# A cross-attention kernel on eight cores: a projection in three rounded passes, paired reciprocals, a rounded gate bias, and seven of 28 tiles normalised by ScalarE

## The chip, the cores and the metric

The kernel runs on all eight cores of one Trainium2 chip. Each core works on its own four of 32 batch entries and nothing passes between cores. The time is the device time of the slowest core, in microseconds (us).

## The reference, cut to what matters

```python
# layer 0, x: (32, 56, 256), memory: (32, 1500, 128)
mp = memory @ W_mem.T
ctx = softmax(x @ mp.T / 16) @ mp
gate = sigmoid(concat(x, ctx) @ W_gate.T + b_gate)
x = rmsnorm(x + gate * ctx) * norm_w
# layer 1, 16 heads of 64
q, k, v = layernorm(x) @ Wq / 8, memory @ Wk, memory @ Wv
attn = softmax(where(mask, q @ k.T, -3.4e38)) @ v     # per head
x = x + tanh(attn_gate) * (attn @ Wo)
x = x + tanh(ff_gate) * (gelu(layernorm(x) @ W1) @ W2)
```

The mask of these inputs leaves only the last 375 of the 1500 keys attended in layer 1. The kernel tests this at run time (`is_general`) and takes the short path (`fast`) where it holds.

## The kernel before, in words

A core holds four batch entries `b`, as two halves `h` of two entries. Layer 0 takes a half at a time: scores (L1237), exponential, transposes (L1244), contexts (L1265), then the gate: `gate_rows` (L1271), `gate_bias` (L1279), `gate_z`, `gate_m`, and the row statistics, `hat`, and the transposed normalised rows (`rows1` L1304, `rows_in` L490 on ScalarE and L870 on VectorE). For each half the queries are then projected (L1308) and multiplied into the key weights (`absorb` L1321), so that keys are never formed.

Layer 1 works on 28 tiles, seven for each entry (16 heads times 56 rows are 896 rows, 128 to a tile). A tile `n` goes: three TensorE matmuls on rounded operands (`score_tile` L1335), mask and row maximum on VectorE (`masked` L881), exponential with row sum on ScalarE (`exp_tile` L508), reciprocal and scaling on VectorE (`reciprocal` L892, `normalise` L896), three transposes on TensorE (`probs_T` L1348), the rounded half copied by ScalarE (`probs_hi` L514), the remainder by VectorE (`probs_lo` L901). Two or three tiles make a group, which TensorE multiplies with the memory (`attend` L1361, nine matmuls) and ScalarE copies out (`outputs_in` L522). When a half is done come `values` (L1377), `attention_out` (L1392, the product with `Wo`, in four parts of two head pairs), `residual` and `hat2` on VectorE, `rows2`, the first feed-forward product `hidden` (L1407), Gelu, and `feed_forward_out` (L1419).

A product of rounded operands is one pass: the type `f32r` is a rounded float32, and an exact value is kept as a rounded part "hi" and the remainder "lo". Score, attend and feed_forward_out are written as hi*hi + hi*lo + lo*hi in `f32r`. `attention_out` and `gate_bias` are plain float32 products, which the trace shows as two matmul records each.

Every engine has one in-order queue, and the order of the calls in each engine's `fast` (ScalarE L606, VectorE L1000, TensorE L1497) is written out by hand, as is the part ahead of it. Engines meet only by semaphores: each step waits for counts and adds one at its end. The buffers that couple them around the change: eight slots of `sc` (RING) for the tiles' probabilities, three PSUM banks for the transposes (TB), one PSUM bank (OB) for the outputs of attend, so that `attend(u)` waits until `outputs_in(u-1)` has emptied it, two PSUM banks for the scores. SyncE issues the loads in order; `w2` waits for both `context_lo` of GpSimd and `wo` for the last `contexts0(1, 2)` (L287 to L292).

```python
def attention_out(h, part):
    pe.wait_ge(wo_in, 16)
    pe.wait_ge(a_v, 2 * h + part // 2 + 1)
    ...
        ins = mm(ps[:, ATTB[h], 0:D], vT[:, h, j].rearrange("p j s -> p (j s)"), wo[:, j, :],
                 start=(j == 0), stop=(j == HP - 1))
```

Of the kernel before, what the change touches and what calls it, by code (L numbers as in the profile page):

```python
# [8 lines left out]
SP = 64  # L9


def xattn_kernel(nc, xt_wmem, gate_w, gate_x, rows, bias_row, ctxt_in, nat_in_d, ctx_in, mask, mask_tail, wq_in_d, wkt_in_d, wv_in_d, wo_in_d, w1_in_d,
# [28 lines left out]
    RING = 8  # L41
    WARM = 9
# [4 lines left out]
    with ExitStack() as stack:  # L47
# [8 lines left out]
        def sem(name):  # L56
# [27 lines left out]
        bgate = sb("bgate", [128, D])  # L84


        late = lent("late", [128, 3, FT, D], f32r)
        w2_hi, wo_hi, wo_lo = late[:, 0], late[:, 1], late[:, 2]
# [25 lines left out]
        x1 = sb("x1", [128, HALVES, D])  # L114
        x2 = sb("x2", [128, HALVES, D])
        zx = x2[:, 1, :]
        yd = sb("yd", [128, HALVES, D])
# [8 lines left out]
        v_hi, v_lo = v_parts[:, 0], v_parts[:, 1]  # L126
        q_lo = sb("q_lo", [128, NB, NQ], f32r)
        vT = sb("vT", [128, HALVES, HP, J, SP])
# [4 lines left out]

        ident = sb("ident", [128, 128])
        first = sb("first", [128, 128])
# [10 lines left out]
        one4 = sb("one4", [NB, 1])  # L146
# [13 lines left out]
        flags = sb("flags", [NB, 1])  # L160
# [51 lines left out]
            sem(n) for n in ("v_u2", "p_r3", "v_hat2", "pe_hatT2", "v_ffT", "a_ffT")]  # L212
        pe_h, a_gelu, pe_y, v_out = [sem(n) for n in ("pe_h", "a_gelu", "pe_y", "v_out")]
        a_hhi, v_hlo, a_w2hi, v_w2lo = [sem(n) for n in ("a_hhi", "v_hlo", "a_w2hi", "v_w2lo")]
        p_hpad = sem("p_hpad")
# [34 lines left out]
        def _(sp):  # L250
# [23 lines left out]
            sp.wait_ge(p_step, 3)  # L274
            load(bgate[0:1, :], bias_row, bias_in)
# [26 lines left out]
        def _(pool):  # L302
# [6 lines left out]
            g.memset(first[:, :], 0.0).then_inc(p_step, 1)  # L309
            g.memset(bgate[:, :], 0.0).then_inc(p_step, 1)  # L310
            pool.wait_ge(p_step, 2)
            g.memset(first[0:1, :], 1.0)
            g.memset(one4[:, :], 1.0).then_inc(p_const, 1)
            g.memset(vT[:, :, :, :, S:SP], 0.0).then_inc(p_pad, 1)
# [21 lines left out]
            def hidden_pads(attended, count):  # L336
                pool.wait_ge(attended, count)
                g.memset(h_hi[:, :, :, :, S:SP].bitcast(fp32), 0.0)
                g.memset(h_lo[:, :, :, :, S:SP].bitcast(fp32), 0.0).then_inc(p_hpad, 1)

# [40 lines left out]
            values_lo(0)  # L381
            stats(0)
            row_scale(0)
            norm_scale(0)
            mask_bias(0)
            context_lo(0)
            context_lo(1)
            mask_bias(1)
            mask_bias(2)
            general = is_general(nc.gpsimd)  # L390
            with pool.If(general == 0):
                values_lo(1)
                mask_bias(3)
                stats(1)
                norm_scale(1)
                row_scale(1)
                stats2(0)
                hidden_pads(pe_o, len(GROUPS))
                stats2(1)
            with pool.Else():  # L400
                mask_bias(3)
                pool.wait_ge(pe_s0[1], 3)
                pool.wait_ge(p_mask, NB)
                general_inputs()
                hidden_pads(a_o, TILES)
                stats2(1)

        @block.scalar
        def _(act):
# [103 lines left out]

            def probs_hi(n):  # L514
# [13 lines left out]
            def values_in(h, k):  # L528
# [3 lines left out]
                    vT[:, h, 4 * k:4 * k + 4, :, 0:S],  # L532
# [8 lines left out]
            def hidden_in(h, k):  # L541
# [4 lines left out]
                    ACT.Gelu).then_inc(a_gelu, 1)  # L546

# [26 lines left out]
            def general_path():  # L574
# [10 lines left out]
                for k in range(2):  # L585
                    for r in range(2):
                        queries_hi(1, k, r)
                values_in(0, 0)
# [17 lines left out]
            def fast():  # L606
                values_hi(1)
# [3 lines left out]
                exp_tile(3)  # L611
                probs_hi(0)
                probs_hi(1)
                exp_tile(4)
                exp_tile(5)
# [15 lines left out]
                probs_hi(7)  # L631
                exp_tile(10)
                exp_tile(11)
                exp_tile(12)
                exp_tile(13)
                queries_in(1, 0)
                outputs_in(2)
                queries_in(1, 1)
                probs_hi(8)
                probs_hi(9)  # L640
                queries_hi(1, 0, 0)
                probs_hi(10)
                queries_hi(1, 0, 1)
                gates_tanh()
                probs_hi(11)
                outputs_in(3)
                probs_hi(12)
                probs_hi(13)
                queries_hi(1, 1, 0)
                queries_hi(1, 1, 1)  # L650
                rms(1)
                outputs_in(4)
                exp_tile(14)
                exp_tile(15)
                outputs_in(5)
                exp_tile(16)
                exp_tile(17)
                exp_tile(18)
                values_in(0, 0)
                second_hi(0)  # L660
                probs_hi(14)
                probs_hi(15)
                probs_hi(16)
                exp_tile(19)
                exp_tile(20)
                exp_tile(21)
                exp_tile(22)
                outputs_in(6)
                probs_hi(17)
                probs_hi(18)  # L670
                values_in(0, 1)
                probs_hi(19)
                exp_tile(23)
                exp_tile(24)
                probs_hi(20)
                exp_tile(25)
# [3 lines left out]
                probs_hi(23)  # L680
                outputs_in(8)
                exp_tile(26)
                probs_hi(24)
                probs_hi(25)
                exp_tile(27)
                second_hi(1)
                outputs_in(9)
                probs_hi(26)
                second_hi(2)
# [10 lines left out]
                hidden_in(0, 1)  # L700
                hidden_in(1, 0)
                hidden_hi(0, 1)
                hidden_hi(1, 0)
                hidden_in(1, 1)
# [4 lines left out]
            exp0(0, 0)  # L709
            context_in(1, 0)  # L710
            exp0(0, 1)
            exp0(0, 2)
            weights0()
            values_hi(0)
            gate_weights_in()
            gate(0)
            squares(0)
            rows_in(0)
            context_hi(0)
# [11 lines left out]
            context_hi(1)  # L731
# [7 lines left out]
        def _(dve):  # L739
# [8 lines left out]
            def find_general():  # L748
# [6 lines left out]
                v.tensor_tensor(flags[:, :], any_s[:, 0:1], any_s[:, 1:2], ALU.max).then_inc(v_flag, 1)  # L755
# [24 lines left out]
            def gate_weights_in():  # L780
                dve.wait_ge(pe_wz, 1)
                v.tensor_copy(wz[:, :], ps[:, 7, 0:D]).then_inc(v_wz, 1)

# [108 lines left out]
            def reciprocal(n):  # L892
                dve.wait_ge(a_exp, n + 1)
                v.reciprocal(rsum[:, n:n + 1], sums[:, n:n + 1]).then_inc(v_rs, 1)

            def normalise(n):  # L896
                p = sc[:, n % RING, :]
                dve.wait_ge(v_rs, n + 1)
                v.tensor_scalar(p, p, rsum[:, n:n + 1], None, ALU.mult).then_inc(v_prob, 1)  # L899

            def probs_lo(n):  # L901
# [4 lines left out]
                                ALU.subtract).then_inc(v_pT, 1)  # L906

# [59 lines left out]
            def general_path():  # L967
# [13 lines left out]
                for k in range(2):  # L981
                    for r in range(2):
                        queries_lo(1, k, r)
                residual(0)
# [3 lines left out]
                for k in range(4):  # L988
                    second_lo(k)
                residual(1)  # L990
# [9 lines left out]
            def fast():  # L1000
                queries_lo(0, 1, 1)
                masked(0)
                masked(1)
                probs0_in(1, 2)
                reciprocal(0)
                masked(2)
                masked(3)
                reciprocal(1)
                normalise(0)
                reciprocal(2)  # L1010
                normalise(1)
                normalise(2)
                reciprocal(3)
                masked(4)
                normalise(3)
                probs_lo(0)
                probs_lo(1)
                contexts0_in()
                reciprocal(4)
                masked(5)  # L1020
                normalise(4)
                contexts0_T_in(1)
                masked(6)
                masked(7)
                probs_lo(2)
                reciprocal(5)
                reciprocal(6)
                gate_sum()
                probs_lo(3)
                normalise(5)  # L1030
                gated(1)
                normalise(6)
                fused(1)
                probs_lo(4)
                scaled(1)
                masked(8)
                probs_lo(5)
                probs_lo(6)
                spread(1)
                reciprocal(7)  # L1040
                variance(1)
                masked(9)
                normalise(7)
# [3 lines left out]
                reciprocal(8)  # L1047
                masked(11)
                masked(12)
                reciprocal(9)  # L1050
                masked(13)
                reciprocal(10)
                reciprocal(11)
                normalise(8)
                probs_lo(7)
                reciprocal(12)
                normalise(9)
                reciprocal(13)
                normalise(10)
                normalise(11)  # L1060
                probs_lo(8)
                probs_lo(9)
                normalise(12)
                normalise(13)
                queries_lo(1, 0, 0)
                queries_lo(1, 0, 1)
                probs_lo(10)
                probs_lo(11)
                probs_lo(12)
                probs_lo(13)  # L1070
                masked(14)
                queries_lo(1, 1, 0)
                queries_lo(1, 1, 1)
                masked(15)
                masked(16)
                masked(17)
                masked(18)
                reciprocal(14)
                reciprocal(15)
# [653 lines left out]
```

## Time and profile before

| what | us |
|---|---|
| median of three runs | 114.55 (113.66 to 114.84) |
| the profiled execution, device time | 114.25 |
| its span on the slowest core (core 4) | 112.4 |
| the spans of the eight cores | 111.0 to 112.4 |
| granted TensorE clock, mean of a core | 0.995 to 1.000 of 2.4 GHz |

The span runs from the first to the last instruction of a core; 1.85 us of the device time lie outside it. All rows below are of core 4. An engine's queue is strictly in order, so a row's start is also the earliest at which all later calls of its engine can start.

### The profile page before, as it was taken

What the parts mean: (1) busy time and instruction counts of PE and PEld (TensorE: products, weight loads), DVE (VectorE), ACT (ScalarE), POOL (GpSimd) and SP (SyncE); (2) the same over time, 40 slices, a digit from 0 to 9 for tenths busy, and PEclk for the clock granted to TensorE, in tenths of its full rate; (3) what the DMA queues carried; (4) which work ended last, traced back from release to release, by engine and by line L of the source; (5) the groups of instructions that cost most, each with busy time, mean ns of one, the idle gap of its engine ahead of it and who ended that gap; (6) DMA issues with size and microseconds to landing.
All of it is one profiled execution on the core that took longest, in us unless ns stands there. A gap on an engine that the chain in (4) does not pass through costs nothing.

```text
span 112.4 us, 2408 instructions; the slowest of 8 cores (111.0 to 112.4 us)
## 1 busy us (share of the span) xinstructions
PE 105.7 (94%) x838; PEld 93.9 (83%) x838; DVE 73.9 (66%) x222; ACT 64.0 (57%) x162; POOL 20.2 (18%) x32
## 2 busy tenths in 40 slices
PE   6947999999999999999999999999999999999980
PEld 6945578645998888998999998999999988999970
DVE  0073677287059999997669688898996555751610
ACT  5001652115889757595876689698887675155400
POOL 5000006032913996023000000000000030200000
PEclk9999999999999999999999999999999999999999
DMA  3898999999700086500007300000000000000011
GB/s 89 220 288 296 332 287 339 320 347 343 288 35 6 0 289 242 222 0 0 0 0 248 131 0 3 0 6 0 0 0 3 0 6 0 0 3 6 3 55 50
DMA packets 3338, 12.52 MB, mean 111 GB/s; under 512 B 373, under 2 KB 762, under 8 KB 2938
## 3 DMA queue, kind: packets, MB, share of 16 engines
q1 hardware_dynamic: 3322, 12.32, 32.9%
q8 instruction: 8, 0.13, 0.5%
q14 instruction: 8, 0.07, 0.2%
HBM read 12.06 MB, written 0.26 MB: 110 GB/s over the span
## 4 chain that ended last, share of the span: by engine, by line
PE 88%; DMA 7%; issue 1%; SPq 1%; DVE 0%; ACT 0%; ACTq 0%
PE ps L1357 9%; PE ps L1316 7%; DMA ctxT<-in_ctxt 7%; PE ps L1414 6%; PE ps L1398 6%; PE ps L1265 5%; PE ps L1344 5%; PE ps L1237 5%; PE ps L1372 5%; PE ps L1374 4%; PE ps L1373 4%; PE ps L1346 4%; PE ps L1345 4%; PE ps L1330 4%; PE ps L1388 3%; PE ps L1244 3%
## 5 line engine op out<-in xcount | busy, mean ns | idle before, releaser
L511 ACT ACTIVATE ctxT<-ctxT,cmin 128x375 f32<-128x375 f32 x28 | 16.9, 606 | 3.4 <-DVE cmin L888 3.3
L905 DVE TENSOR_TENSOR pT_lo<-ps,pT_hi 125x384 fp32r<-125x384 f32 x28 | 14.6, 550 | 4.6 <-ACT pT_hi L520 4.4
L888 DVE CUSTOM_DVE_ANT_0 ctxT<-ps,mbias 128x375 f32<-128x375 f32 x28 | 14.9, 542 | 2.1 <-issue 1.6
L520 ACT ACTIVATE pT_hi<-ps 125x384 fp32r<-125x384 f32 x28 | 12.8, 491 | 3.7 <-PE ps L1357 3.7
L1357 PE MATMUL ps<-ident,ctxT 128*125 128x128 f32 x84 | 12.1, 276 | 0.0
L1357 PEld LDWEIGHTS ps<-ident,ctxT 128*125 128x125 f32 x84 | 11.2, 187 | 0.4
L1372 PE MATMUL ps<-pT_hi,cn_hi 125*128 125x256 f32 (+1 forms) x36 | 11.5, 319 | 0.1
L899 DVE TENSOR_SCALAR ctxT<-ctxT,rsum 128x375 f32<-128x375 f32 x28 | 11.3, 430 | 0.0
L1344 PE MATMUL ps<-cT_hi,q_hi 128*128 128x376 f32 x28 | 10.8, 386 | 0.0
L1374 PE MATMUL ps<-pT_hi,cn_lo 125*128 125x256 f32 (+1 forms) x36 | 10.8, 300 | 0.0
L1373 PE MATMUL ps<-pT_lo,cn_hi 125*128 125x256 f32 (+1 forms) x36 | 10.8, 300 | 0.0
L357 POOL TENSOR_TENSOR small<-small,neg_half 128x1 f32<-128x1 f32 x2 | 1.5, 740 | 45.1 <-DVE small L917 45.1
L1346 PE MATMUL ps<-cT_hi,q_lo 128*128 128x376 f32 x28 | 9.3, 334 | 0.0
L1345 PE MATMUL ps<-cT_lo,q_hi 128*128 128x376 f32 x28 | 9.3, 333 | 0.0
L1316 PEld LDWEIGHTS ps<-lnT,wq 128*128 128x128 f32 x64 | 7.4, 192 | 0.7 <-issue 0.6
L1316 PE MATMUL ps<-lnT,wq 128*128 128x112 f32 x64 | 7.7, 276 | 0.3 <-ACT lnT L487 0.3
L1237 PE MATMUL ps<-ctxT,q0T 128*64 128x500 f32 x24 | 5.9, 598 | 2.0 <-DMA ctxT<-in_ctxt 2.0
L1398 PE MATMUL ps<-wo,vT 128*128 128x256 f32 x32 | 7.7, 379 | 0.0
L525 ACT ACTIVATE oT<-ps 128x256 f32<-128x256 f32 (+1 forms) x12 | 5.0, 419 | 4.5 <-PE ps L1374 4.3
L1414 PE MATMUL ps<-ffT,wq 128*128 128x112 f32 x64 | 7.4, 274 | 0.0
L1414 PEld LDWEIGHTS ps<-ffT,wq 128*128 128x128 f32 x64 | 7.4, 192 | 0.1
L1372 PEld LDWEIGHTS ps<-pT_hi,cn_hi 125*128 125x128 f32 x36 | 6.8, 189 | 0.5 <-issue 0.5
(138 smaller groups left out, 224.2 us busy)
## 6 DMA issues: line engine op xcount, KB each, us to landing
ctxT<-in_ctxt SPq DMA_DIRECT2D x6, 500.0 KB, 10.1
ctx<-in_ctx SPq DMA_DIRECT2D x2, 768.0 KB, 18.9
wq<-in_wq SPq DMA_DIRECT2D x2, 512.0 KB, 15.0
ctxT<-in_w SPq DMA_DIRECT2D x1, 1024.0 KB, 6.0
wo<-in_wo SPq DMA_DIRECT2D x1, 1024.0 KB, 5.9
wq<-in_w SPq DMA_DIRECT2D x1, 1024.0 KB, 6.1
ctx<-in_nat SPq DMA_DIRECT2D x1, 512.0 KB, 10.4
wkT<-in_wkt SPq DMA_DIRECT2D x1, 512.0 KB, 17.8
```

What stands on the lines that cost most here:

```text
L511: nc.scalar.activation(v, v, ACT.Exp, bias=cmin[:, n:n + 1], scale=-1.0, accum_out=sums[:, n:n + 1]).then_inc(a_exp, 1)
L888: v.tensor_tensor_reduce(out=sc[:, n % RING, :], in0=ps[:, SB[n % 2], ODD:ODD + CH], in1=mbias[:, b, :], scale=-1.0, scalar=-NEG, op0=ALU. ...
L905: v.tensor_tensor(pT_lo[0:KP, u % 2, :, cols], transposed(n), pT_hi[0:KP, u % 2, :, cols].bitcast(fp32), ALU.subtract).then_inc(v_pT, 1)
L1316: ins = mm(ps[:, QB[h][k], i * T:(i + 1) * T], wq[:, k, t, i * 128:(i + 1) * 128], lnT[:, t, :], start=(t == 0), stop=(t == DT - 1))
L1344: mm(bank, q_hi[:, b, cols], cT_hi[:, b, :], start=True, stop=False)
L1345: mm(bank, q_hi[:, b, cols], cT_lo[:, b, :], start=False, stop=False)
L1357: ins = tr(ps[0:KP, TBANK + n % TB, t * 128:(t + 1) * 128], sc[:, n % RING, t * KP:(t + 1) * KP], ident[:, :])
L1372: mm(ps[:, OB, 0:w], cn_hi[0:KP, b, t, :], hi, start=(t == 0), stop=False)
L1373: mm(ps[:, OB, 0:w], cn_hi[0:KP, b, t, :], lo, start=False, stop=False)
L1374: ins = mm(ps[:, OB, 0:w], cn_lo[0:KP, b, t, :], hi, start=False, stop=(t == KT - 1))
L1398: ins = mm(ps[:, ATTB[h], 0:D], vT[:, h, j].rearrange("p j s -> p (j s)"), wo[:, j, :], start=(j == 0), stop=(j == HP - 1))
L1414: ins = mm(ps[:, W1B[h][k], i * T:(i + 1) * T], w1[:, t, f * 128:(f + 1) * 128], ffT[:, t, :], start=(t == 0), stop=(t == DT - 1))
```

## The change

It has five parts.

1. **Projection.** `attention_out` becomes three `f32r` matmuls for each head pair. `values_in` writes the rounded part `v_hi` in place of `vT`, VectorE makes `v_lo` out of the PSUM bank (`values_lo`, four calls), and `Wo` is split by ScalarE (`output_hi`, four calls) and VectorE (`output_lo`, four calls).
2. **Reciprocals** are taken for two tiles at once (14 instead of 28), after both exponentials.
3. **Bias.** ScalarE and VectorE split the bias (`bias_hi`, `bias_lo`); `gate_bias` is two `f32r` matmuls in place of one float32 product.
4. **Normalisation** of tiles 3, 7, 11, 17, 20, 23 and 25 goes from VectorE to ScalarE.
5. **Orders.** All engines' orders are new. Some that matter: ahead of `fast`, ScalarE makes both `context_hi` early, TensorE does `scores0(1, 0)` ahead of `gate_rows(1)` and `gate_bias(1)` ahead of `rows1(0)`, and GpSimd does `values_lo(0)` after three mask tiles. In `fast`, `values(0)` and the first two parts of `attention_out(0)` come later among the tiles, and three of the four `second_hi` (rounding of W2) come at tiles 12 and 13.

The product that finds the general case also has 64 columns of flags in place of one. The diff, cut:

```diff
+    ACT_NORMS = (3, 7, 11, 17, 20, 23, 25)
...
-            sp.wait_ge(p_step, 3)
-            load(bgate[0:1, :], bias_row, bias_in)
+            load(bgate[:, :], bias_row, bias_in)
...
+            def bias_hi():
+                act.wait_ge(bias_in, 16)
+                act.wait_ge(p_bg, 1)
+                nc.scalar.activation(bg_hi[0:1, :], bgate[:, :], ACT.Copy).then_inc(a_bghi, 1)
...
+            def normalise(n):
+                act.wait_ge(v_rs, n // 2 + 1)
+                nc.scalar.activation(sc[:, n % RING, :], sc[:, n % RING, :], ACT.Copy,
+                                     scale=rsum[:, n:n + 1]).then_inc(a_prob, 1)
...
+            def output_hi(k):
+                act.wait_ge(wo_in, 16)
+                nc.scalar.activation(wo_hi[:, 2 * k:2 * k + 2, :], wo[:, 2 * k:2 * k + 2, :],
+                                     ACT.Copy).then_inc(a_wohi, 1)
...
-            def reciprocal(n):
-                dve.wait_ge(a_exp, n + 1)
-                v.reciprocal(rsum[:, n:n + 1], sums[:, n:n + 1]).then_inc(v_rs, 1)
+            def reciprocals(m):
+                dve.wait_ge(a_exp, 2 * m + 2)
+                v.reciprocal(rsum[:, 2 * m:2 * m + 2], sums[:, 2 * m:2 * m + 2]).then_inc(v_rs, 1)
...
+            def values_lo(h, k):
+                dve.wait_ge(a_v, HALVES * h + k + 1)
+                v.tensor_tensor(v_lo[h][:, 4 * k:4 * k + 4, :, 0:S],
+                                ps[:, VB[h][k], 0:4 * T].rearrange("p (k j s) -> p k j s", k=4, j=J),
+                                v_hi[h][:, 4 * k:4 * k + 4, :, 0:S].bitcast(fp32), ALU.subtract).then_inc(v_vlo, 1)
+
+            def output_lo(k):
+                part = slice(2 * k, 2 * k + 2)
+                dve.wait_ge(a_wohi, k + 1)
+                v.tensor_tensor(wo_lo[:, part, :], wo[:, part, :], wo_hi[:, part, :].bitcast(fp32),
+                                ALU.subtract).then_inc(v_wolo, 1)
...
             def gate_bias(h):
-                pe.wait_ge(bias_in, 16)
+                pe.wait_ge(v_bglo, 1)
                 pe.wait_ge(p_const, 2)
-                ins = mm(ps[:, 7, 0:D], first[:, :], bgate[:, :], start=False, stop=(h == 1))
+                mm(ps[:, 7, 0:D], first[:, :], bg_hi[:, :], start=False, stop=False)
+                ins = mm(ps[:, 7, 0:D], first[:, :], bg_lo, start=False, stop=(h == 1))
...
-                pe.wait_ge(v_prob, n + 1)
+                if n in ACT_NORMS:
+                    pe.wait_ge(a_prob, ACT_NORMS.index(n) + 1)
+                else:
+                    pe.wait_ge(v_prob, n + 1 - sum(m < n for m in ACT_NORMS))
...
+            def attention_out(h, part, usual=True):
                 pe.wait_ge(wo_in, 16)
-                pe.wait_ge(a_v, 2 * h + part // 2 + 1)
+                pe.wait_ge(v_wolo, 4)
+                pe.wait_ge(v_vlo, 2 * h + part // 2 + 1)
...
                 for j in range(2 * part, 2 * part + 2):
-                    ins = mm(ps[:, ATTB[h], 0:D], vT[:, h, j].rearrange("p j s -> p (j s)"), wo[:, j, :],
-                             start=(j == 0), stop=(j == HP - 1))
+                    hi, lo = [part[h][:, j].rearrange("p j s -> p (j s)") for part in (v_hi, v_lo)]
+                    mm(ps[:, ATTB[h], 0:D], hi, wo_hi[:, j, :], start=(j == 0), stop=False)
+                    mm(ps[:, ATTB[h], 0:D], hi, wo_lo[:, j, :], start=False, stop=False)
+                    ins = mm(ps[:, ATTB[h], 0:D], lo, wo_hi[:, j, :], start=False, stop=(j == HP - 1))
```

Of the orders, ScalarE's from tile 6 to the second attend (before it was: exp 6, hi 3, hi 4, gate, exp 7, outputs 0, hi 5, hi 6, rms, squares, outputs 1):

```diff
                 probs_hi(2)
+                normalise(3)
                 exp_tile(6)
+                gate(1)
                 probs_hi(3)
                 probs_hi(4)
-                gate(1)
                 exp_tile(7)
+                output_hi(0)
+                normalise(7)
                 outputs_in(0)
+                squares(1)
                 probs_hi(5)
                 probs_hi(6)
-                rms(0)
-                squares(1)
                 outputs_in(1)
```

and of VectorE's end, `values_lo(1, 0)` and `values_lo(1, 1)` between `hat2(0)` and `rows2_in(0)`, with three `second_lo` ahead of `residual(1)` where there were two.

## Rows read from the trace of the kernel before

**Rows 1.** The page, part 1: busy time, share, instructions of each engine.

```profile
PE 105.7 (94%) x838; PEld 93.9 (83%) x838; DVE 73.9 (66%) x222; ACT 64.0 (57%) x162; POOL 20.2 (18%) x32
```

**Rows 2.** Who waited for whom, TensorE: waited in total, times, longest.

```profile
PE ps L1316 <- ACT lnT L487: 0.3, 1, 0.3
```

**Rows 3.** The chain that ended last, in order of time: start, length (us), what.

```profile
13.81 0.99 PE ps L1237 x4
...
19.51 1.06 PE ps L1277 x4
...
20.68 0.43 PE ps L1282 x2
21.11 0.65 PE ps L1294 x2
...
22.33 1.10 PE ps L1277 x4
23.43 2.67 PE ps L1237 x12
26.09 0.38 PE ps L1301 x2
...
27.16 3.80 PE ps L1316 x32
...
90.44 1.68 PE ps L1388 x32
92.12 0.44 PE ps L1301 x2
92.56 3.46 PE ps L1398 x16
...
104.29 0.13 PE ps L1426
...
109.13 0.13 PE ps L1428
```

**Rows 4.** Groups by line and shape: busy, mean ns of one, idle before.

```profile
L511 ACT ACTIVATE ctxT<-ctxT,cmin 128x375 f32<-128x375 f32 x28 | 16.9, 606 | 3.4 <-DVE cmin L888 3.3
L899 DVE TENSOR_SCALAR ctxT<-ctxT,rsum 128x375 f32<-128x375 f32 x28 | 11.3, 430 | 0.0
L894 DVE RECIPROCAL rsum<-sums 128x1 f32<-128x1 f32 x28 | 3.7, 150 | 0.1
L934 DVE TENSOR_TENSOR rest_r<-ctxT,late 128x512 fp32r<-128x512 f32 x4 | 2.6, 683 | 0.0
L552 ACT ACTIVATE late<-ctxT 128x512 fp32r<-128x512 f32 x4 | 2.5, 626 | 0.0
L531 ACT ACTIVATE vT<-ps 128x448 f32<-128x448 f32 x4 | 2.2, 543 | 0.2 <-PE ps L1388 0.2
L481 ACT ACTIVATE x<-x,small 128x256 f32<-128x256 f32 x2 | 1.0, 520 | 0.0
```

**Rows 5.** Windows of the span: PE, PEld, DVE, ACT, POOL busy, clock, DMA.

```profile
45.00:55.00 10.00, 9.93 (x70) 9.36 (x69) 8.48 (x31) 7.53 (x24) 1.67 (x4) 1.00 0.15 61
65.00:75.00 10.00, 10.00 (x87) 9.51 (x86) 8.82 (x35) 8.22 (x25) 0.00 (x0) 1.00 0.01 2
75.00:90.40 15.40, 15.40 (x111) 14.78 (x110) 12.57 (x40) 11.48 (x32) 0.00 (x0) 1.00 0.01 2
```

**Rows 6.** Timeline, 20 to 55 us: start, length, instruction, idle before.

```profile
20.72 0.29 DVE L821 COPY c0T<-ps 128x128 f32<-128x128 f32 x1 [0.76 <-PE ps L1288]
...
26.57 0.45 ACT L487 ACTIVATE lnT<-ps,rows 128x112 f32<-128x112 f32 x1 [2.77 <-PE ps L1301]
...
41.31 0.33 SPq L252 DMA_DIRECT2D wo<-in_wo  x1
...
47.50 0.49 ACT L525 ACTIVATE oT<-ps 128x384 f32<-128x384 f32 x1 [1.12 <-PE ps L1374]
```

**Rows 7.** The page, part 6, DMA issues: KB, us from issue to landing.

```profile
wo<-in_wo SPq DMA_DIRECT2D x1, 1024.0 KB, 5.9
```

More of the change, by code:

```diff
@@ L131, in xattn_kernel @@
         mbias = sb("mbias", [128, NB, CH])
+        v_hi, v_lo = [[parts[:, k] for parts in (v_parts0, v_parts)] for k in range(2)]
         ident = sb("ident", [128, 128])
-        first = sb("first", [128, 128])
+        first = sb("first", [128, 128], f32r)
         warm = yd[:, 0, 0:128]
@@ L587, in general_path @@
                         queries_hi(1, k, r)
+                for k in range(4):
+                    output_hi(k)
                 values_in(0, 0)
@@ L630, in fast @@
                 rows_in(1)
-                probs_hi(7)
                 exp_tile(10)
+                rms(0)
                 exp_tile(11)
                 exp_tile(12)
+                probs_hi(7)
+                output_hi(1)
                 exp_tile(13)
                 queries_in(1, 0)
-                outputs_in(2)
+                normalise(11)
                 queries_in(1, 1)
@@ L680, in fast @@
                 probs_hi(23)
+                normalise(25)
                 outputs_in(8)
                 exp_tile(26)
+                exp_tile(27)
                 probs_hi(24)
                 probs_hi(25)
[L685 to L686 removed]
                 outputs_in(9)
                 probs_hi(26)
[L689 removed]
                 probs_hi(27)
@@ L709, in _ @@
             exp0(0, 0)
+            exp0(0, 1)
             context_in(1, 0)
-            exp0(0, 1)
             exp0(0, 2)
             weights0()
-            values_hi(0)
+            context_hi(0)
+            bias_hi()
             gate_weights_in()
@@ L717, in _ @@
             squares(0)
+            context_hi(1)
+            values_hi(0)
             rows_in(0)
-            context_hi(0)
             gate_rows_in()
@@ L983, in general_path @@
                         queries_lo(1, k, r)
+                for k in range(4):
+                    output_lo(k)
+                values_lo(0, 0)
+                values_lo(0, 1)
                 residual(0)
@@ L989, in general_path @@
                     second_lo(k)
+                values_lo(1, 0)
+                values_lo(1, 1)
                 residual(1)
@@ L1119, in fast @@
                 probs_lo(23)
-                masked(27)
+                second_lo(0)
+                values_lo(0, 1)
+                reciprocals(13)
+                normalise(26)
+                normalise(27)
                 probs_lo(24)
                 probs_lo(25)
-                reciprocal(26)
-                reciprocal(27)
-                normalise(26)
-                normalise(27)
                 probs_lo(26)
@@ L1130, in fast @@
                 hat2(0)
+                values_lo(1, 0)
+                values_lo(1, 1)
                 rows2_in(0)
-                second_lo(0)
                 second_lo(1)
-                residual(1)
                 second_lo(2)
                 second_lo(3)
+                residual(1)
                 hat2(1)
@@ L1484, in general_path @@
                 for part in range(4):
-                    attention_out(1, part)
+                    attention_out(1, part, usual=False)
                 for part in range(2):
@@ L1574, in fast @@
                 attend(8)
-                score_tile(27)
+                attention_out(0, 1)
                 probs_T(24)
```

305 lines of the change are left out of this document (159 added, 146 removed).

## The prediction

> **What bounds the kernel now.** I read the page's busy times first. They put TensorE at 94% of the span, VectorE at 66%, ScalarE at 57% [rows 1]. A busy TensorE may still be waiting, so the second view is who waited for whom: from the first scores to the last product TensorE has one listed wait, 0.3 us for the normalised rows of the first half [rows 2]. The third is the chain that ended last in order of time [rows 3]: the reader is to see one TensorE piece ending where the next begins, from the first scores to 109 us, except for that one ScalarE wait, at 26.57 [rows 6]. So a microsecond less TensorE work is a microsecond less span, as long as nobody makes TensorE wait for something new. The fourth view is the stages [rows 5]: among the tiles VectorE has 8.2 to 8.8 of 10 us busy and ScalarE 7.5 to 8.2 (ScalarE's count includes the short reads of the accumulator, which lie partly beside the next instruction). So both have little room, and each queue is in order: that is where new waits will come from.
>
> The Trainium skill, page "Trainium Kernel Development and Optimization", section Best Practices, judges TensorE by its weight loads and not by its matmul time. For the whole span that is 84% (93.9 of 112.4) against 94% [rows 1], and by it TensorE would have 17% of room and savings on it would be worth little; this is the rival "no bound" below. Stage by stage the trace speaks against it: between 45 and 90 us the loads are busy 9.4 to 9.6 of 10 us [rows 5].
>
> **The change, part by part.**
>
> *Projection, TensorE.* Before: the second half's 16 matmul records are one piece of 3.46 us (at 92.56) [rows 3], 0.216 each; the first half's 16, in four parts among the tiles, are as long (0.86 a part): 6.9 us. After: 6 rounded matmuls for a part, 48 in all, of the same 128x128 by 256 shape as `feed_forward_out`. From the end of the piece at 104.29 (104.42) to the end of the one at 109.13 (109.26) there are 41 of them, 4.84 us, or 0.118 each [rows 3]. 48 x 0.118 = 5.7 us. Saved: 1.2 us, all on the path, 0.6 in either half. The bound from the other side: if a rounded pass cost as much as a float32 record (0.216), it would be 10.4 us, 3.5 us more; the nearest row has the very shape, so I take 0.118.
>
> *Bias.* 0.43 us for a call becomes 0.24. In the first half this is worth nothing: the next product needs `c0T`, which VectorE only has at 21.01 us [rows 6], and the chain shows that product at 0.65 us for two records where 0.43 is its work [rows 3]. In the second half the 0.2 us is real, but it meets the new order ahead of the queries. Now: `gate_rows(1)` (1.10), three score groups (2.67), `rows1(0)` (0.38), then ScalarE's 0.45 with the bias product under it, and the queries at 27.16. After: `scores0(1, 0)` stands alone (0.99 as the piece at 13.81, where three together take 0.89 each), `gate_rows(1)` follows a 64-column group (1.06, as the piece at 19.51, against 0.86 of pure work), two more score groups (1.8), the bias (0.24 and 0.2 for the change of column groups), `rows1(0)` (0.22), then 0.1 to start, ScalarE's 0.45 [rows 6] and 0.14 to start the queries. From 22.2: 0.99 + 1.06 + 1.8 + 0.44 + 0.22 + 0.69 = 5.2, so the queries start at 27.4. The bias no longer covers the wait for ScalarE. Cost: +0.25 us; if `rows1(0)` is held up by neither, between 0 and +0.45. `context_hi(1)` and `values_hi(0)` now stand ahead of `rows_in(0)` on ScalarE; it was idle 2.77 us there [rows 6], and they need about 0.85 each (752 and 768 columns, from 0.63 for 512 [rows 4]), so they fit.
>
> *The second half's projection, the end.* `attention_out(1, 0)` used to start when `rows2(0)` was done, at 92.56. It now also waits for `values_in(1, 0)` (0.54 [rows 4]) and `values_lo(1, 0)`. The latter is not in the trace; its nearest row is `second_lo`, 0.68 for 512 columns [rows 4], so 0.62 for 448. The first four heads' values are out of TensorE at about 91.3 (half of the piece of 1.68 at 90.44): 91.3 + 0.1 + 0.54 + 0.05 + 0.62 + 0.1 = 92.7. A hole of 0.15 us; if `hat2(0)` in front of it is late, up to 0.5; at best nothing. `values_lo(1, 1)` is ready at 93.4, when parts 0 and 1 (1.4 us) are still running. Behind it three `second_lo` (2.0 us) end at 95.8, when `residual(1)` can start anyway; and `rows2(1)` has the 3.56 us of `hidden(0)` as its cover. The rest of the end is as before.
>
> *VectorE, among the tiles.* Off: 7 normalisations of 0.43 (3.0) and 14 reciprocals of 0.15 (2.1). On: four `output_lo` of 0.68 (2.7) and, within the tiles, two `values_lo` of 0.62 (1.2). The sum is -1.2 us in 56, so nothing changes by load. A paired reciprocal waits for the later exponential, 0.6 us [rows 4] after the first; its tile is covered by the eight slots of `sc`, and if not, that is 0.6 us once.
>
> *ScalarE, among the tiles.* On: four `output_hi` of 0.63 (2.5) and seven normalisations. These are not in the trace: 128x375 with a scale from memory lies between 0.52 (128x256 scaled, L481) and 0.61 (the exponential, same size) [rows 4]; I take 0.6, so 4.2 us. Off: `context_hi(1)`, 0.8. Together +5.9 us in 56, on an engine with about 8 us of waiting there. This is the critical term. I walked the four queues from 34 us on with these rows, and TensorE has to wait for ScalarE at these places:
> - *attend(1)* needs `outputs_in(0)`, and ahead of that now stand `output_hi(0)` and `normalise(7)`. `output_hi(0)` itself needs `wo`, issued at 41.3 and 5.9 us on the way [rows 6, 7], so not before 47.0. Then 47.0 + 0.6 + 0.55 + 0.5 = 48.65, while TensorE reaches attend(1) at 48.2 (it was there at 48.1; one score tile of 0.5 is now ahead of it, and the old order's holes are not). Before, `outputs_in(0)` ran at 47.50, after 1.12 us of idleness [rows 6]. Wait: 0.35 to 0.45.
> - *attend(2)* needs `outputs_in(1)` and `probs_lo(6)`, behind the same delay: 0.2.
> - *tile 17's scores* need the last `queries_lo`, behind `second_hi(0)`, `(1)`: 0.2.
> - *attend(7)* needs `outputs_in(6)`, behind `normalise(20)`, two `values_in`, `output_hi(3)`: 0.15, by less careful overlap 0.6.
>
> That is 0.9 us of waits. The old order had about 0.5 us of its own (one of 0.2 is at the same attend(1), others of 0.15 at tiles 0 and 7), which the new one mostly avoids. Net +0.4. The ends: -0.5 if the new order has no hole at all, +1.5 if the walk errs the wrong way at each.
>
> **The sum** against the profiled execution: 112.4 - 1.2 (projection) + 0.25 (ahead of the queries) + 0.15 (second half's values) + 0.4 (ScalarE among the tiles) = 112.0 us of span, with 1.85 around it 113.85. The median of the runs shown is 0.3 above the profiled execution's 114.25, so I forecast 114.0, half a per cent under the median.
>
> **Rivals.**
> - *The orders fit.* ScalarE's additions fall into its idle time and no hole is new: -1.2, and -0.5 for the old holes, 0 to +0.2 ahead of the queries. Span 110.9, time 112.9. For it: every hole I found is under 0.5 us, less than one instruction, and the load sums still leave room. Against: the 47.0 of `wo` is a transfer's time, which no order on ScalarE moves.
> - *ScalarE becomes the bound (the slower side).* Place: ScalarE's queue from the landing of `wo` to `outputs_in(8)`, 47 to 84 us. Price: what its normalisations and conversions exceed its idle time. From the point at which a scaling costs 0.75 us and not 0.6 and `output_hi` 0.75, the queue is full and each further delay goes to attend: +1.6 us to my sum (11 instructions of 0.15). With the three holes at their upper ends, +1.1. Time 115.5 or more. Against: both have a row of the same size at 0.61 and 0.63.
> - *No bound* (the skill's rule): TensorE's savings are absorbed elsewhere and the span stays, 114.4. Against: rows 2 and 5.
> - *A rounded pass is no cheaper than a float32 record*, so that the change doesn't do what it says: +3.5, 117.5. Against: the row at 109.13.
>
> **How the numbers follow.** The forecast case (a net of -0.9 to +0.5 us) has 0.50, of which 0.03 lie beyond 1% faster. Orders fit: 0.25. ScalarE bound: 0.14. No bound: 0.08. No cheaper pass: 0.03. A measurement of this kernel can tell about 1%, 1.15 us, from no change. Faster by over that: 0.25 + 0.03 = 0.28. Slower: 0.14 + 0.03 = 0.17. Within: 0.55. The range goes from the fitting orders, 112.6, to where the ScalarE case begins to bite, 115.2; the forecast case alone is 113.4 to 114.8.
>
> **What would show it.** In the changed profile: 48 matmuls of `attention_out` at 0.118 in the chain (right) or not; the queries of the first half starting about 0.25 later than 27.16 at the same first transfer; a piece of ScalarE in the chain or a gap ahead of attend(1) near 48 us, of some 0.4 us, and ScalarE over 9 of 10 us busy between 45 and 80; a hole of 0.15 us ahead of `attention_out(1, 0)`. The forecast is wrong if TensorE's chain has no ScalarE or VectorE piece among the tiles (then it is 113) or several above 0.5 us (then 115.5). The time of the first context transfer differs from core to core and moves the whole span with it, so starts are to be compared from there.

## The result and the profile after

The changed kernel takes 114.92 us (median of 12 runs), the kernel before 114.03 us beside it; the ratio is 1.0065 [1.0038, 1.0092] (in brackets, here and below, its 95% interval). The forecast was 114.0 us, half a per cent under the 114.55 shown before: the time lies inside the range and within 1%, but on the other side of no change. In some executions, of any kernel, the cores of a die get a lower clock and the time is longer; the ratios, and the times of the experiments, leave these out.

The busy times of the slowest core, and the chain's shares by engine:

```profile
span 113.2 us, 2446 instructions; the slowest of 8 cores (110.6 to 113.2 us)
...
PE 104.9 (93%) x854; PEld 93.7 (83%) x854; DVE 76.6 (68%) x210; ACT 69.1 (61%) x174; POOL 20.1 (18%) x35
```

TensorE's work shrank by 0.8 us against [rows 1], and the span grew by as much. VectorE was forecast to lose load among the tiles and is busy 2.7 us longer in all, 1.5 of them in one instruction that the timeline below shows on another core. Who waited for whom, TensorE, on the slowest core, between the first scores and the last product (total, times, longest):

```profile
PE ps L1322 <- DVE p0T L837: 1.1, 1, 1.1
PE ps L1374 <- ACT lnT L508: 0.7, 1, 0.7
PE ps L1463 <- issue: 0.3, 1, 0.3
```

Where there was one listed wait of 0.3 [rows 2], there are three. The first stands at `contexts0(0, 2)`, ahead of everything that the prediction looked at. The next views are of core 4, whose span (112.4) is that of the core shown before. The chain that ended last, in order of time (start, length, what):

```profile
14.64 0.65 PE ps L1301 x4
15.31 0.22 DVE p0T L837
15.53 0.38 issue
15.91 0.15 DVE s_junk L846
16.11 0.17 DVE rsum L849
16.31 1.77 DVE v L852
18.08 0.60 DVE p0T L837
18.73 1.09 PE ps L1322 x16
...
26.82 0.23 PE ps L1359 x2
27.13 0.46 ACT lnT L508
27.59 0.14 issue
27.72 3.79 PE ps L1374 x32
...
41.58 6.06 DMA wo<-in_wo
...
48.20 0.59 ACT ctxT L537
48.80 0.39 ACT oT L551
...
92.03 0.37 PE ps L1359 x2
92.40 0.33 issue
92.72 0.36 PE ps L1463
```

[Rows 3] was almost all TensorE's from the first scores on. There one piece of ScalarE, ahead of the queries, was the exception. Here there are three more of any length: VectorE at 15 to 18 us, the transfer of `wo` with ScalarE behind it, and a gap ahead of the second half's projection. The timeline shows what ran beside them (start, length, instruction, idle before):

```profile
16.28 1.78 POOL L330 TENSOR_TENSOR cT_lo<-ctxT,cT_hi 128x752 fp32r<-128x752 f32 x1 [13.61 <-ACT cT_hi L433]
16.31 1.77 DVE L852 TENSOR_SCALAR v<-w,rsum 128x3 f32<-128x3 f32 x1
18.00 0.68 DVE L837 COPY p0T<-ps 125x512 f32<-125x512 f32 x1
...
47.67 0.63 ACT L576 ACTIVATE wo_hi<-wo 128x512 fp32r<-128x512 f32 x1 [0.68 <-DMA wo<-in_wo]
48.20 0.59 ACT L537 ACTIVATE ctxT<-ctxT,rsum 128x375 f32<-128x375 f32 x1
...
49.32 0.36 PE L1433 MATMUL ps<-pT_hi,cn_hi 125*128 125x256 f32 x1 [0.31 <-ACT oT L551]
...
91.31 0.55 ACT L557 ACTIVATE v_parts<-ps 128x448 fp32r<-128x448 f32 x1
91.89 1.39 DVE L961 TENSOR_TENSOR v_parts<-ps,v_parts 128x448 fp32r<-128x448 f32 x2
92.72 0.36 PE L1463 MATMUL ps<-wo_hi,v_parts 128*128 128x256 f32 x1 [0.33 <-issue]
```

The first two lines are the ones to see. VectorE's product has three columns, and lasts as long as GpSimd's 752 columns, which started 0.03 us earlier; so it is on all eight cores (1.76 or 1.77 us). In the kernel before, the product and GpSimd's first wide subtraction (there of 768 columns) stood one after the other; its timeline:

```profile
17.35 0.23 DVE L801 TENSOR_SCALAR v<-w,rsum 128x3 f32<-128x3 f32 x1
...
17.73 1.83 POOL L328 TENSOR_TENSOR cn_lo<-ctx,cn_hi 125x768 fp32r<-125x768 f32 x1 [15.39 <-DVE v L801]
```

The product took 0.23 us, and GpSimd waited for it: its `values_lo(0)` (VectorE's new `values_lo`, with two arguments, is another step) begins with a wait on `v_v3`. The change puts `context_lo(0)` ahead in GpSimd's queue, and that has no such wait.

Groups by shape (busy, mean ns, idle before) and two windows (PE, PEld, DVE, ACT, POOL busy, clock, DMA) of the changed kernel:

```profile
L537 ACT ACTIVATE ctxT<-ctxT,rsum 128x375 f32<-128x375 f32 x7 | 4.2, 605 | 0.0
...
L576 ACT ACTIVATE wo_hi<-wo 128x512 fp32r<-128x512 f32 x4 | 2.5, 632 | 0.7 <-DMA wo<-in_wo 0.7
...
L945 DVE RECIPROCAL rsum<-sums 128x2 f32<-128x2 f32 x14 | 2.2, 158 | 0.7 <-ACT ctxT L532 0.5
```

```profile
45.00:55.00 10.00, 9.69 (x70) 9.45 (x70) 8.17 (x29) 8.37 (x26) 2.31 (x5) 1.00 0.19 79
65.00:75.00 10.00, 10.00 (x92) 9.58 (x91) 9.31 (x31) 9.70 (x30) 0.00 (x0) 1.00 0.00 1
```

Against [rows 5] ScalarE went from 8.22 to 9.70 of 10 us between 65 and 75, VectorE from 8.82 to 9.31, and TensorE still shows no idle time there.

In the changed kernel the first scores start between 6.9 and 9.3 us, with the first context transfer, so I cut each core's span at TensorE's own starts. Each number is the median over the eight cores of one profiled execution, in us:

| kernel | first scores to first queries | queries to second half's values | values to `hidden(0)` | `hidden(0)` to the end of VectorE's last step (`yd`) | whole |
|---|---|---|---|---|---|
| before | 18.11 | 63.22 | 5.48 | 13.91 | 100.73 |
| changed | 19.69 | 62.13 | 5.35 | 13.93 | 101.15 |
| e1_guard | 18.34 | 62.24 | 5.35 | 13.94 | 100.04 |
| e2_before_early | 19.51 | 63.23 | 5.48 | 13.91 | 102.13 |
| e3_old_entry | 18.11 | 62.13 | 5.35 | 13.94 | 99.71 |
| e4_wo_later | 18.38 | 62.00 | 5.35 | 13.94 | 99.62 |
| e5_float_projection | 18.07 | 62.52 | 5.45 | 13.93 | 99.99 |
| e6_vector_normalises | 18.07 | 62.65 | 5.35 | 13.94 | 100.08 |
| e7_hi_first | 18.07 | 61.99 | 4.79 | 13.94 | 98.82 |
| e8_shares_scalar | 18.33 | 62.29 | 5.35 | 13.94 | 99.93 |

(The last column is the median of each core's whole and not the sum of the medians beside it; the two differ by up to 0.2 us. In the first section TensorE also waits up to 1.3 us for a late context transfer of the second half, on cores that differ from execution to execution. So an edit is read from the section that it touches.) The changed kernel loses 1.58 us ahead of the queries, gains 1.09 among the tiles and 0.13 at the second half's projection. Each of these has its experiment. The sections lose 0.4 us and the measured times 0.9. Part of the difference is the spread among the cores, as the time is that of the slowest: the tiles take 63.2 us on every core of the kernel before, and 61.97 to 62.56 in the changed one. On core 4 the gain there is only 0.66 us, and its whole is 0.83 longer. The rest one profiled execution doesn't place.

### The profile page after: what moved, and what is told of

Its sections match the earlier page's. It is cut to its first block, busy times and chain, and to the rows that moved or that the text cites. A ratio compares the mean times of both kernels' runs of the same rounds, so it can differ in the third digit from the quotient of the medians.

```text
span 113.2 us, 2446 instructions; the slowest of 8 cores (110.6 to 113.2 us)
## 1 busy us (share of the span) xinstructions
PE 104.9 (93%) x854; PEld 93.7 (83%) x854; DVE 76.6 (68%) x210; ACT 69.1 (61%) x174; POOL 20.1 (18%) x35
## 4 chain that ended last, share of the span: by engine, by line
PE 85%; DMA 7%; DVE 3%; issue 1%; SPq 1%; ACT 0%; ACTq 0%
PE ps L1418 9%; DMA ctxT<-in_ctxt 7%; PE ps L1374 6%; PE ps L1480 6%; PE ps L1294 5%; PE ps L1433 5%; PE ps L1402 5%; PE ps L1322 4%; PE ps L1434 4%; PE ps L1435 4%; PE ps L1404 4%; PE ps L1403 4%; PE ps L1388 4%; PE ps L1449 3%; PE ps L1301 2%; PE ps L1492 2%
## 5 line engine op out<-in xcount | busy, mean ns | idle before, releaser
L950 DVE TENSOR_SCALAR ctxT<-ctxT,rsum 128x375 f32<-128x375 f32 x21 | 8.1, 410 | 0.1
L1434 PEld LDWEIGHTS ps<-pT_lo,cn_hi 125*128 125x128 f32 x36 | 6.8, 189 | 0.0
L1435 PEld LDWEIGHTS ps<-pT_hi,cn_lo 125*128 125x128 f32 x36 | 6.8, 189 | 0.0
```

The lines of the kernel that those rows point to most:

```text
L1434: mm(ps[:, OB, 0:w], cn_hi[0:KP, b, t, :], lo, start=False, stop=False)
L1435: ins = mm(ps[:, OB, 0:w], cn_lo[0:KP, b, t, :], hi, start=False, stop=(t == KT - 1))
```

## The experiments

Theory A: GpSimd's subtraction, which the change lets run beside VectorE's three-column product, holds that product, and that is what turned a gain into a loss. Rival B: the entry's new order on TensorE costs it. Rival C: the projection or ScalarE's additions among the tiles give back what was saved.

**e1_guard**, the changed kernel with the old wait put ahead of the moved step:

```
 def context_lo(h):
     pool.wait_ge(a_cT, h + 1)
+    if h == 0:
+        pool.wait_ge(v_v3, 1)
```

> The changed kernel, with one wait added: context_lo(0) on GpSimd also waits until VectorE has made v3 (as values_lo(0) does before and after the change). Theory A (GpSimd's subtraction holds VectorE off a scalar product of three columns: 1.77 us at 16.31 in the profile after, 0.23 us before): that product takes 0.23 us again, TensorE's 1.1 us wait for p0T goes, and the time falls by 1.4 us to about 113.5, below the kernel before (ratio to before 0.993 to 0.998). Theory B (the waits for ScalarE and VectorE among the tiles cost the time, and TensorE's early wait is made up later): the time falls by less than 0.5 us and stays above the kernel before.

**e2_before_early**, the kernel before without its wait:

```
 def values_lo(h):
     pool.wait_ge(a_cn, h + 1)
-    if h == 0:
-        pool.wait_ge(v_v3, 1)
```

> The kernel before, with one wait taken away: values_lo(0) on GpSimd starts when its rounded part is there (about 17.3 us) and not after v3 (17.6 us). Theory A: the two instructions meet, v3 takes 1.5 to 1.9 us, TensorE waits for p0T, and the time rises by 0.9 to 1.5 us. Theory B (the long scalar product in the changed kernel is something else, such as the new order of VectorE): v3 stays at 0.23 us and the time is that of the kernel before, within 0.3 us.

Measured: e1_guard 113.47 us, ratio to the kernel before 0.9958 [0.993, 0.9987]; e2_before_early 114.88 us, 1.0087 [1.0058, 1.0117]. One wait, taken from the old kernel, costs it no less than the whole change did (1.40 us against 0.42 by the table; the intervals of the two ratios overlap). Given to the new one, it makes it faster than the old. Timelines, first of e1_guard, then of e2_before_early:

```profile
16.44 0.23 DVE L854 TENSOR_SCALAR v<-w,rsum 128x3 f32<-128x3 f32 x1
16.74 0.69 DVE L839 COPY p0T<-ps 125x512 f32<-125x512 f32 x1
16.82 1.79 POOL L332 TENSOR_TENSOR cT_lo<-ctxT,cT_hi 128x752 fp32r<-128x752 f32 x1 [14.15 <-DVE v L854]
```

```profile
16.46 1.85 POOL L326 TENSOR_TENSOR cn_lo<-ctx,cn_hi 125x768 fp32r<-125x768 f32 x1 [14.13 <-ACT cn_hi L424]
16.48 1.86 DVE L799 TENSOR_SCALAR v<-w,rsum 128x3 f32<-128x3 f32 x1
18.25 0.68 DVE L784 COPY p0T<-ps 125x512 f32<-125x512 f32 x1
18.98 1.09 PE L1263 MATMUL ps<-ctx,p0T 125*64 125x128 f32 x16 [0.65 <-DVE p0T L784]
```

In the first the product takes 0.23 us and GpSimd comes behind it; in the second it takes 1.86 us beside GpSimd's 1.85. By the table the guard is worth 19.69 - 18.34 = 1.35 us, and its absence 19.51 - 18.11 = 1.40. Theory A holds, in both directions and in both kernels; without the wait the product is held on all eight cores of either.

**e8_shares_scalar** asks what is held: VectorE as a whole, or this product. The changed kernel, without the guard, makes the three columns on ScalarE:

```
+act.wait_ge(v_rs0, 1)
+nc.scalar.activation(v3[:, :], w3[:, :], ACT.Copy, scale=rsum0[:, 0:1]).then_inc(v_v3, 1)
-v.tensor_scalar(v3[:, :], w3[:, :], rsum0[:, 0:1], None, ALU.mult).then_inc(v_v3, 1)
```

> The changed kernel without any added wait, but v3, the product of three columns, made by ScalarE, so that GpSimd's context_lo(0) runs beside VectorE's copies out of PSUM only. Theory A1 (what GpSimd's subtraction holds up is a VectorE operation that reads SBUF alone, such as v3): the copies of p0T keep their 0.69 us beside it, TensorE's wait goes, and the time falls by 1.1 to 1.4 us to that of e1_guard. Theory A2 (any VectorE operation that starts beside it is held up): the copy of p0T takes 1.5 us or more, and the time stays at the changed kernel's.

Measured: 113.46 us (median of seven), 0.9986 [0.9944, 1.0027], an interval too wide to tell it from e1_guard or from no change; the sections place it with e1_guard (18.33 beside 18.34 in the first, where the changed kernel has 19.69). Its timeline:

```profile
16.82 1.78 POOL L330 TENSOR_TENSOR cT_lo<-ctxT,cT_hi 128x752 fp32r<-128x752 f32 x1 [14.15 <-ACT cT_hi L433]
17.15 0.69 DVE L842 COPY p0T<-ps 125x512 f32<-125x512 f32 x1 [0.33 <-PE ps L1305]
```

The copy out of PSUM lies wholly inside GpSimd's 1.78 us and keeps its 0.69. So VectorE isn't stopped as an engine; the product that reads SBUF was. The two instructions differ in kind and size too, so that the source is what counts is the likely reading and not isolated by this run.

**e3_old_entry**, e1_guard with TensorE's old order ahead of the queries:

```
+gate_rows(1)
 scores0(1, 0)
-gate_rows(1)
 scores0(1, 1)
 scores0(1, 2)
+rows1(0)
 gate_bias(1)
-rows1(0)
```

> e1_guard with TensorE's old order ahead of the queries: gate_rows(1) before scores0(1, 0), and gate_bias(1) after rows1(0), where it lies under ScalarE's 0.45 us. Theory of the prediction: the new order costs 0.25 us and the bias's 0.2 us is regained neither way, so 0.2 to 0.4 us less than e1_guard, the queries starting that much earlier after the first scores. Rival: the two orders are equal within 0.1 us, since what the old one saves it waits for the normalised rows.

Measured: 113.14 us, 0.9924 [0.9893, 0.9956]. The first section goes from 18.34 to 18.11, the whole from 100.04 to 99.71. The bias product again lies under ScalarE's read of the rows. Rival B was real, but a sixth of A's size. (The interval overlaps that of e1_guard; the section's number, the same in e3_old_entry and in the kernel before, carries this.)

**e4_wo_later**, e3_old_entry with ScalarE's `output_hi(0)` behind `outputs_in(1)`, so that nothing that waits for `wo` stands ahead of `attend(1)`:

```
-output_hi(0)
 normalise(7)
 ...
 outputs_in(1)
+output_hi(0)
```

> e3_old_entry with output_hi(0) on ScalarE moved from ahead of normalise(7) to behind outputs_in(1), so that no instruction waits for the transfer of wo ahead of attend(1). Theory of the prediction: attend(1) no longer waits 0.4 to 0.5 us (48.8 to 49.3 in the profile after), and the time is 0.3 to 0.5 us below e3_old_entry, about 112.8. Rival: the wait moves to attend(2) or to the tiles' normalisation, since ScalarE is 9.7 of 10 us busy between 65 and 75 us in the profile after, and the time is within 0.15 us of e3_old_entry.

Measured: 112.76 us, 0.9895 [0.9859, 0.9931]; among the tiles the median goes from 62.13 to 62.00. That is less than half of what the hole at attend(1) was forecast to cost, because half of the cores never had it: in e3_old_entry four cores take 62.00 or 62.01 us among the tiles and four 62.24 to 62.36, and here all eight take 61.98 to 62.02. On the cores that had it the edit is worth 0.2 to 0.35 us; the measured times differ by 0.38, with intervals that overlap. The changed kernel shows what decides. On cores 0, 3, 5 and 6 the transfer of `wo` took 4.8 to 5.0 us, and the tiles 61.97 to 62.04. On cores 1, 2, 4 and 7 it took 5.7 to 6.1 us, and the tiles 62.22 to 62.56; TensorE was idle ahead of attend(1) for 0.31 us on core 4, 0.34 on core 1, 0.10 on core 7, and on core 2 only its first matmul was long (0.35).

**e5_float_projection**, e3_old_entry with the old float32 projection (and so without `output_hi`, `output_lo` and the two-argument `values_lo`):

```
-mm(ps, hi, wo_hi[:, j, :]); mm(ps, hi, wo_lo[:, j, :]); mm(ps, lo, wo_hi[:, j, :])
+mm(ps, vT[:, h, j], wo[:, j, :])
```

> e3_old_entry with the projection as before: float32 products of vT and wo, and output_hi, output_lo and values_lo left out (the result is the same function). It tells what the three passes are worth with all else changed. Theory of the prediction: TensorE gets 1.2 us longer, and the holes that ScalarE's and the second half's conversions made (0.4 us at attend(1), 0.5 us ahead of attention_out(1, 0)) go, so 0.3 to 0.6 us slower than e3_old_entry, 113.5 to 113.7. Rival: the passes are worth their full 1.2 us, so 114.3 or more; second rival: they are worth nothing, within 0.15 us.

Measured: 113.14 us, 0.9933 [0.9908, 0.9959], not to be told from e3_old_entry by the times. The sections that the projection touches go from 62.13 to 62.52 and from 5.35 to 5.45: the three passes are worth 0.5 us net, not 1.2. Among the tiles, against the cores of e3_old_entry that have no hole for `wo` (62.00), it is 0.52 of the 0.6 us that the first half's passes save. At the second half's projection only 0.10 us is left, though its 24 matmuls of 0.118 us take 0.6 us less than the 16 of 0.216; the gap and the slow first matmul behind it, seen above at 92.40, take the rest.

**e6_vector_normalises**, e3_old_entry with all 28 normalisations on VectorE:

```
-ACT_NORMS = (3, 7, 11, 17, 20, 23, 25)
+ACT_NORMS = ()
```

> e3_old_entry with all 28 tiles normalised by VectorE, each in its place behind the neighbouring tile's. It tells what the seven on ScalarE are worth. Theory that VectorE is what the tiles need relieved (9.3 of 10 us busy between 65 and 75 us in the profile after): 7 x 0.41 = 2.9 us more on VectorE make TensorE wait, 0.5 us or more slower. Rival, that ScalarE's load costs as much as it gives (9.7 of 10 us busy there): within 0.2 us of e3_old_entry, or faster.

Measured: 113.43 us (median of ten), 0.9957 [0.9927, 0.9986]. Among the tiles it is 62.65 instead of 62.13, 0.52 us worse. The same window as above, first of e3_old_entry, then of this kernel:

```profile
65.00:75.00 10.00, 10.00 (x90) 9.58 (x90) 9.41 (x34) 9.71 (x29) 0.00 (x0) 1.00 0.01 2
```

```profile
65.00:75.00 10.00, 10.00 (x88) 9.21 (x88) 9.67 (x34) 8.78 (x27) 0.00 (x0) 1.00 0.00 1
```

VectorE is now the fuller one, 9.67 of 10, and ScalarE has 8.78. The seven normalisations take ScalarE to 9.71 and leave VectorE at 9.41, which pays, but uses up ScalarE's room. So rival C was not what turned the gain into a loss: the tiles gain 1.09 us in the changed kernel, and both parts, the projection and the seven normalisations, are worth about 0.5 us there.

**e7_hi_first**, e4_wo_later with the second half's projection in another order: the four products that need only the rounded values first, then the wait for VectorE's rest, then the other two:

```
+pe.wait_ge(a_v, 2 * h + part // 2 + 1)
+for j in ...: hi x wo_hi, hi x wo_lo
 pe.wait_ge(v_vlo, 2 * h + part // 2 + 1)
+for j in ...: lo x wo_hi
```

> e4_wo_later with the second half's attention_out reordered within each part: the four products of the rounded values v_hi first, which wait only for ScalarE, and the two of v_lo behind them. Theory: the 0.57 us hole ahead of attention_out(1, 0) (92.4 to 92.9 in the profile after) is VectorE's values_lo(1, 0), 0.7 us, and the four first products fill it: 0.4 to 0.5 us faster than e4_wo_later, 112.3. Rival: residual(1) or the feed-forward's conversions are next, so that the gain is handed to a wait ahead of rows2(1): within 0.15 us of e4_wo_later.

Measured: 112.06 us (median of five), 0.9847 [0.9793, 0.99], the fastest kernel of this study; its interval overlaps that of e4_wo_later, and the section below tells them apart. Its chain at that place:

```profile
90.48 0.37 PE ps L1361 x2
90.84 0.12 PE ps L1465
...
91.08 0.12 PE ps L1465
```

`rows2(0)` ends at 90.85 and the projection runs on with 0.12 us for a matmul, where the changed kernel had a gap of 0.33 us and a first matmul of 0.36. The section falls from 5.35 to 4.79, 0.56 us.

## Why the prediction was wrong, point by point

- **The failed step is one that isn't in the sum.** Of the moved steps the prediction went through those of TensorE, ScalarE and VectorE, and put GpSimd's new order at nothing without a reason. `context_lo(0)` was moved ahead of `values_lo(0)`, and with it ahead of the wait on `v_v3` which kept GpSimd's first wide subtraction off VectorE's product. Price: 0.23 us became 1.77, the copy behind it was late, `contexts0(0, 2)` waited 1.1 us; 1.35 us from the first scores on (e1_guard), 1.40 in the other kernel (e2_before_early). It shows in a row that the bias step names: VectorE copies `c0T` at 20.72 [rows 6], 11.64 us behind core 4's first scores at 9.08; after the change at 21.03, 12.99 us behind 8.04.
- **How the number came out.** Added to 114.0 the missing 1.35 us give 115.4, on the slower side; the rest was off the other way. In changes of the span, the sum had -0.4 us, with this term it is +0.95, and the sections give +0.42 in the median and +0.83 on core 4. None of the rivals was it, and the 0.17 for slower stood on ScalarE and on a rounded pass that is no cheaper. So that the time lies inside the range is luck: one error was set against others.
- The Trainium skill, page "SBUF — State Buffer", section "SBUF: two separate sides", calls the port pair that VectorE and GpSimd share an exclusive lock: whichever of a GpSimd instruction and a VectorE one that uses both ports starts first has it for its whole length. The Trainium skill, page "VectorE: DVE Perf Modes", section "Why PSUM operands drop a tier", says that a source in PSUM excludes that use. By these rules the product at 16.31, if it uses both ports, waits for the subtraction at 16.28, and the copy of e8_shares_scalar waits for nothing; the trace agrees with both, with 1.77 and 0.69 us, though no run here shows which ports an instruction uses. Weighed at the first wide GpSimd instruction, they would have given the missing term: the subtraction's 1.8 us less the product's 0.2, measured as 1.54 on the product and 1.35 on the section.
- **TensorE is the bound: right, and so is the price of a rounded pass.** The second half's 24 matmuls run from 92.72 (the first takes 0.36) to 95.79, so the other 23 take (95.79 - 93.08) / 23 = 0.118 us each, as forecast. "Rounded pass no cheaper" is out.
- **Hole at the second half's values: a term mis-sized.** Forecast 0.15 us; it was 0.33 of idleness and 0.24 in the first matmul behind it, 0.57. The projection could start at 92.72, as forecast (92.7), but `rows2(0)` was done at 92.40, not 92.56. So of the 0.6 us that the second half's passes save, 0.13 stayed; e7_hi_first gets 0.56 back. The prediction has when the operand would be ready, but not what the first matmul after a wait costs.
- **Ahead of the queries: right.** Forecast +0.25 us, measured +0.23 by the section (e1_guard against e3_old_entry). The walk itself came out too: from 22.50 to 27.72 it is 5.22 us, against 5.2. Only its start was late.
- **ScalarE among the tiles: pessimistic.** A normalisation took 605 ns against the 0.6 us forecast, and an `output_hi` 632 against 0.63: right. Of the 0.9 us of holes only that of attend(1) was there, on half of the cores, and on core 4 it cost 0.55 us against e4_wo_later; at attend(2), tile 17 and attend(7) TensorE was idle for no more than 0.1 us on any core. The section gained 1.09 us in the median and 0.66 on core 4, where the sum had 0.6 less 0.4, so 0.2. "Orders fit" (1.7 us of gain less the entry's) was the better description of this stretch, but its 112.9 us needs the missing term at nothing.
- **Loads among the tiles: both mis-sized.** The prediction's 5.9 us more on ScalarE are 5.2 in the lengths of its instructions, but its busy time, which counts overlapping instructions once, went only from 48.29 to 51.72 us (core 4, queries to second half's values), so it had more room than thought; that this is the reason is likely, not shown. On VectorE the forecast was 1.2 us less: the lengths fell by 0.6, as a `second_lo` of 0.68 had also moved there, and the busy time went from 51.08 to 51.24. The prediction concluded that "nothing changes by load"; e6_vector_normalises shows that the load taken off VectorE is worth 0.52 us.
- **Two slips of arithmetic**, neither of which decides: 41.3 plus 5.9 is 47.2 and not 47.0 (`wo` landed at 47.64 on core 4), and 113.85 plus the 0.3 named beside it is 114.15, not 114.0.
- **Not separated**: paired reciprocals (158 ns for two tiles against 150 for one [rows 4]), the rounded bias and the rest of the orders. Together with the moved normalisations they are worth about 0.7 us (e5_float_projection against before: 63.22 to 62.52 among the tiles).
- **"No bound"** (the rival by the weight loads, from the Trainium skill, page "Trainium Kernel Development and Optimization", section "Best Practices"): out. With the guard the kernel is faster than the one before, and e5_float_projection shows 0.5 of the 1.2 us of TensorE's savings in the span; what is missing is the hole at the second half, and partly `wo`, and not room on TensorE.

By sections the changed kernel is, in us: +1.35 (GpSimd), +0.23 (entry), -1.09 (tiles), -0.13 (second half), +0.02 (end), so +0.4.

## What to carry to other kernels

When a diff changes an engine's order, list for every moved step the waits it had in front of it before and no longer has, GpSimd's queue included: a wait can, without saying so, keep two engines apart. A wide GpSimd subtraction on SBUF that started just ahead of a tiny VectorE product on the critical path held it for its whole length, in both kernels here; put the tiny one in front by a wait, or on another engine. And where a product is split into a rounded part and a rest, multiply the rounded part first, since the rest is made from it and so comes later.

## What the hardware showed that I had not expected

- A VectorE product of 128x3 in SBUF lasts 0.23 us alone and 1.77 or 1.86 us beside a GpSimd subtraction of 1.78 or 1.85 that started 0.02 to 0.03 us earlier; a 125x512 copy out of PSUM inside such a subtraction keeps its 0.69.
- The hold isn't always for the whole instruction. Beside GpSimd's mask step the kernel before has a normalisation at 0.69 instead of 0.40, though the mask step lasts 1.50 and started first; its timeline:

```profile
42.57 1.50 POOL L333 TENSOR_SCALAR mbias<-mask_u 128x375 f32<-128x375 uint8 x1
42.59 0.69 DVE L899 TENSOR_SCALAR ctxT<-ctxT,rsum 128x375 f32<-128x375 f32 x1
...
45.72 0.40 DVE L899 TENSOR_SCALAR ctxT<-ctxT,rsum 128x375 f32<-128x375 f32 x1
```

By the rule of the Trainium skill, page "SBUF — State Buffer", section "SBUF: two separate sides", it would have taken some 1.9 (an estimate: 1.50 less 0.02, and its own 0.40); here the measurement decides. The kept traces have it in more places: a normalisation that starts 0.01 to 0.12 us into a mask step lasts 0.59 to 0.69 us, one that starts 0.5 to 0.9 us into it 0.40 to 0.41, and one that starts 1.0 to 1.1 us into it 0.60 to 0.73, ending 0.2 us behind the mask step. So the mask step holds VectorE near its start and again near its end, and not between. GpSimd reads bytes with one input there, and two float32 inputs in the subtraction; which of these matters was not tried.
- In the chain the first matmul behind a wait adds 0.36 us and those behind it 0.12 each (128x128 by 256, rounded operands), so the wait of 0.33 us at 92.40 costs 0.57. The one of 0.31 us ahead of attend(1) shows the same: 0.55 us later than in e4_wo_later.
